# Second graph layer: the first row tile's exponential is turned ahead of the last tile's two products, and its low part stands amid the features' low parts

## What was changed

On TensorE the first step's ten transposes (`turn_exp1(0)`) are issued after the product of block 7 with row tile 8, ahead of the two products of row tile 9; the second step's transposes (`turn_exp1(1)`) then wait for two products' sums fewer to have left PSUM. On VectorE the second five of the features' low parts move from behind the last product's bias to behind the last but one's, and the first step's low part (`rest_exp1(0)`), which came after all products' biases and the third step's scores, comes right behind the first five.

```diff
@@ TensorE
+            def turn_exp1(r):
+                n_dst = rows[r % NT]
+                e.wait_ge(S.exp1, r + 1)
+                if r == 0:
+                    e.wait_ge(S.rowsT, 4 * NP)
+                if r == 1:
+                    e.wait_ge(S.res1, XLS1 - 2)
+                if r >= 2:
+                    e.wait_ge(S.et_lo, r - 1)
...
             for p, step in enumerate(order1):
                 gemm1(p)
...
                         last.then_inc(S.rows_turned, 1)
-            def turn_exp1(r):
...
-                if r == 1:
-                    e.wait_ge(S.res1, XLS1)
...
+                if step == (BLOCKS1 - 1, NT - 2):
+                    turn_exp1(0)
...
-            turn_exp1(0)
             for r in range(ROWS1):
                 if r + 1 < ROWS1:
                     turn_exp1(r + 1)
@@ VectorE
-                if step[0] == BLOCKS1 - 1 and step[1] in (8, 9):
-                    for s in range(5 * (step[1] - 8), 5 * (step[1] - 7)):
+                if step == (BLOCKS1 - 1, NT - 2):
+                    for s in range(HT):
+                        rest_xl_first(s)
+                    rest_exp1(0)
+                if step == (BLOCKS1 - 2, NT - 1):
+                    for s in range(HT, NT):
                         rest_xl_first(s)
             leaky1(2)
...
-            rest_exp1(0)
             for r in range(ROWS1):
                 if r + 2 < ROWS1:
                     least1(r + 2)
```

More of the change, by code:

```diff
@@ L924, in gemm1 @@
                 last.then_inc(S.gemm1, 1)
+            def turn_exp1(r):
[7 more added lines that the diff above has]
+                    e.wait_ge(S.et_lo, r - 1)
+                for s in range(NT):
+                    m = rows[s]
+                    last = e.transpose(turn1[r % 2][0:m, s, 0:n_dst], slot1(r)[0:n_dst, s * P:s * P + m],
+                                       ident[0:n_dst, 0:n_dst])
+                last.then_inc(S.turned1, 1)
             e.wait_ge(S.kept0, ROWS0)
@@ L1700, in recip1 @@
                 e.reciprocal(to, to).then_inc(S.recip1, 1)
[L1702 to L1706, removed]
             def h_stats(i):
@@ L1745, in one_more_edge, with rest_exp1 @@
                                        op0=ALU.mult, op1=ALU.add).then_inc(S.lc1, 1)
+            def rest_exp1(r):
+                w = rows[r % NT]
+                e.wait_ge(S.et_hi, r + 1)
+                e.tensor_tensor(et_lo[r % 2][:, :, 0:w], turn1[r % 2][:, :, 0:w], et_hi[r % 2][:, :, 0:w].bitcast(F32),
+                                ALU.subtract).then_inc(S.et_lo, 1)
             scored = DOTS1_EARLY
```

## The program it belongs to

```python
xl = (x @ W1).reshape(n, heads, out_ch)          # 1250 x 4 x 256
alpha_src = jnp.einsum('nhc,hc->nh', xl, a_src)
alpha_dst = jnp.einsum('nhc,hc->nh', xl, a_dst)
e = jax.nn.leaky_relu(alpha_src[src] + alpha_dst[dst], 0.2)
m = jax.ops.segment_max(e, dst, num_segments=n)
e = jnp.exp(e - m[dst])
s = jax.ops.segment_sum(e, dst, num_segments=n)
alpha = e / (s[dst] + 1e-16)
out = jax.ops.segment_sum(xl[src] * alpha[:, :, None], dst, num_segments=n)
...
h = relu(layer_norm(out)) + (x @ Wr1 + br1)      # the residual product
```

## Where the time went without the edit

| | before |
|---|---|
| median of 3 runs | 1194.26 us (1192.18 to 1196.44) |
| profiled execution: its own time | 1192.1 us |
| profiled execution: span | 1190.3 us |
| mean granted TensorE clock | 0.976 |
| TensorE (PE) busy | 1085.8 us, 91% |
| VectorE (DVE) busy | 993.9 us, 84% |
| ScalarE (ACT) busy | 654.5 us, 55% |
| GpSimd (POOL) busy | 145.4 us, 12% |

### Profiler output for the unedited kernel

One profiled execution on the slowest core, in us unless ns is written; L12 is line 12 of the kernel. 1 busy time (PEld: TensorE's weight loads), 2 busy tenths in 40 slices (PEclk: granted clock), 3 DMA queues, 4 the chain that ended last, 5 costly groups with the idle time before them and its releaser, 6 DMA issues.

```text
span 1190.3 us, 20787 instructions
## 1 busy us (share of the span) xinstructions
PE 1085.8 (91%) x7873; PEld 910.2 (76%) x7873; DVE 993.9 (84%) x1698; ACT 654.5 (55%) x1070; POOL 145.4 (12%) x155
## 2 busy tenths in 40 slices
PE   6887679988898898799999999999989999999996
PEld 3443556666666666699999899999978888788885
DVE  6988999999999999894884799999797765277864
ACT  6444989999899999422200377676712311232431
POOL 1000000000000000000036021020500025321111
PEclk9999879999999999999999999999989999999998
DMA  3011302020202110653045510204052024245111
GB/s 140 27 62 47 130 2 87 1 88 1 87 5 84 38 55 7 219 176 126 28 142 195 208 43 2 80 1 142 2 177 67 28 78 168 78 147 177 67 64 50
DMA packets 39858, 98.94 MB, mean 83 GB/s; under 512 B 4467, under 2 KB 17147, under 8 KB 39765
## 3 DMA queue, kind: packets, MB, share of 16 engines
q1 hardware_dynamic: 39766, 97.66, 24.1%
HBM read 70.74 MB, written 26.90 MB: 82 GB/s over the span
## 4 chain that ended last, share of the span: by engine, by line
PE 59%; DVE 25%; issue 10%; ACT 3%; DVEq 1%; DMA 1%; POOL 0%; SPq 0%; POOLq 0%; ACTq 0%
PE psum L1005 13%; PE psum L922 13%; PE psum L970 12%; DVE R L1539 12%; PE psum L1033 9%; DVE R L1525 6%; PE psum L701 3%; PE psum L955 3%; PE psum L986 1%; ACT R L1154 1%; PE psum L805 1%; PE psum L1016 1%; ACT R L1170 1%; DVE LC L1503 1%; DVE R L1401 1%
## 5 line engine op out<-in xcount | busy, mean ns | idle before, releaser
L864 PE MATMUL psum<-ident,R 128*128 128x128 f32 (+3 forms) x1200 | 161.0, 284 | 45.1 <-ACT R L1154 44.9
L864 PEld LDWEIGHTS psum<-ident,R 128*128 128x128 f32 (+3 forms) x1200 | 130.7, 144 | 86.8 <-ACT R L1154 74.2
L1539 DVE CUSTOM_DVE_ANT_0 R<-R,LC 128x1250 f32<-128x1250 f32 x120 | 176.0, 1468 | 0.0
L1154 ACT ACTIVATE R<-R,row_max 128x1250 f32<-128x1250 f32 x120 | 161.4, 1345 | 5.2 <-DVE row_max L1539 4.0
L878 PE MATMUL psum<-R 128*64 128x256 f32 (+3 forms) x1200 | 149.5, 388 | 0.0
L1170 ACT COPY R<-psum 128x1280 f32<-128x1280 f32 x120 | 143.3, 1194 | 1.5 <-PE psum L864 1.5
L922 PE MATMUL psum<-w_hi,x1T_hi 128*128 128x256 f32 (+1 forms) x480 | 136.3, 284 | 2.7 <-issue 1.6
L922 PE MATMUL psum<-w_lo,x1T_hi 128*128 128x256 f32 (+1 forms) x480 | 135.0, 281 | 0.0
L922 PE MATMUL psum<-w_hi,x1T_lo 128*128 128x256 f32 (+1 forms) x480 | 134.9, 281 | 0.0
L1525 DVE SCALAR_TENSOR_TENSOR R<-R 128x1250 f32<-128x1250 f32 x80 | 122.5, 1532 | 0.0
L1986 POOL TENSOR_TENSOR rstd<-rstd,minus_half 128x1 f32<-128x1 f32 (+1 forms) x40 | 30.5, 763 | 712.2 <-DVE rstd L1552 712.2
(11 more groups left out here) (223 smaller groups left out, 2569.8 us busy)
## 6 DMA issues: line engine op xcount, KB each, us to landing
R<-rows_spill SPq DMA_DIRECT2D x20, 625.0 KB, 5.2
rowbuf<-rows_spill SPq DMA_DIRECT2D x14, 625.0 KB, 5.3
lc_spill<-LC SPq DMA_DIRECT2D x9, 625.0 KB
LC<-lc_spill SPq DMA_DIRECT2D x9, 625.0 KB, 5.8
res_spill<-colbuf SPq DMA_DIRECT2D x36, 128.0 KB, 2.4
R<-res_spill SPq DMA_DIRECT2D x9, 512.0 KB, 3.4
R<-in_x_dram SPq DMA_DIRECT2D x1, 3456.0 KB
res_spill<-R SPq DMA_DIRECT2D x9, 384.0 KB
```

Source lines behind the costliest of these rows:

```text
L864: last = e.transpose(turn0[r % 2][0:m, s, 0:n_dst], ring[0:n_dst, r % RING0, s * P:s * P + m], ident[0:n_dst, 0:n_dst])
L1154: e.activation(ring[0:m, r % RING0, :], ring[0:m, r % RING0, :], ACT.Exp, bias=row_max[0:m, r % RING:r % RING + 1], scale=-1.0, accum_out= ...
L1539: e.tensor_tensor_reduce(slot, slot, LC[0:m, i, :], 1.0, MIN_CEILING, ALU.add, ALU.min, row_max[0:m, r % RING:r % RING + 1]).then_inc(S.le ...
```

## A guess before measuring

TensorE was taken to bound the stage before and after. Of 3.6 us won at the seam, a third of a chance of losing up to 1.7 us left about 3.2 us: 1191.0 us, range 1188.6 to 1193.6.

## On the chip

New time over old: 0.9978, so close to no change.

| | before | after |
|---|---|---|
| median time | 1194.94 us (22 runs) | 1191.95 us (22 runs) |
| ratio | | 0.9978, 95% interval 0.9969 to 0.9986 |
| profiled execution: span | 1190.3 us | 1192.6 us |
| mean granted TensorE clock | 0.976 | 0.976 |
| TensorE busy | 1085.8 us | 1086.8 us |

The change makes the kernel faster by 0.22%, 2.6 us of 1194.94 (1.7 to 3.7 by the interval; the two medians alone differ by 2.99 us, which lies inside it). The profiled execution is longer than that of before, though. So the spans can't be compared as they stand: the seam that the change touches has to be cut out of them. Its start is taken as the first matmul of the product of block 6 with row tile 9, or in the changed order the first transposes, which stand just before it; its end is the end of the second step's 30 attention matmuls.

The account below looks back on a forecast made before the run.

Parts of the forecast that it names:

- the second 30 matmuls: At the seam, in the second step's attention matmuls on TensorE: they start at 681.1 instead of 684.66, 3.6 us won.
- What is won at the seam is kept to the end: After the seam: TensorE is busy for all of 170 us from 690 to 860 us, so the gain should last.
- VectorE's order sets the second step: At the seam: scores of steps 2 and 3 stay ahead of the second low part, moving up only about 1.5 us.
- The stall and the slow matmuls: At the seam on TensorE: 2.80 us standing still and 30 matmuls at clock 0.67, worth 2.8 + 1.7 = 4.5 us.
- The second low part: On VectorE at the seam: starts at about 679.7 instead of 681.17 and is done by 681.1.
- The third of a chance that the short waits bring the low clock back: Around the third step's transposes: two short waits, about 1.1 us, may lower the clock, losing up to 1.7 us.
- The way to the other side: Transposes amid the products delay their sums, low clock enters VectorE's order: a microsecond or two lost, about 1195.5 us; slower 0.06.

## Looking back

### Why the prediction was right

The forecast was 1191.0 us, about 3.2 us less than before (3.6 us if TensorE's clock stayed full, with a third of a chance that it would not). The timed ratio of 0.9978 (0.9969 to 0.9986) is 2.6 us. In the traces the seam, which is the stretch from the last row tile's two products (with the ten transposes that now stand ahead of them) to the end of the second step's 30 matmuls, fell from 19.48 to 16.33 us, by 3.15 us. The measured time, 1191.95 us, is 0.95 us above the forecast; 0.7 us of that lies in the kernel before, which took 1194.26 us in the 3 runs that the forecast counts from and 1194.94 in the 22 of the comparison.

- **The main cause of the gain** is that the first step's low part went into VectorE's idle time, which the transposes ahead of the last products made possible. Two things follow from it. TensorE's stall of 2.8 us ahead of the first 30 attention matmuls closed, and with it went the low clock behind it. And VectorE reached the second step's low part 1.46 us earlier, which is what the second 30 matmuls wait for in the changed kernel. With the stall of the kernel before merely filled by matmuls nobody reads, and VectorE's order untouched, the seam shrank from 19.48 to 17.99 us, by 1.5 us (ratio 0.9986, 0.9974 to 0.9997): that is the clock's share. The other 1.66 us, down to the 16.33 us of the change, are VectorE's: with the second low part delayed again, by one more score pass in the changed kernel, the second 30 started 14.03 us after the seam's start, and with the 3.86 us that they take at the full clock the seam would be an estimated 17.89 us, no better than with the filled stall alone.

- **What is won at the seam is kept to the end**, as forecast: from the end of the second step to the end of the span all six profiled kernels took 501.8 to 502.7 us. TensorE is busy for all of the 170 us from 690 to 860 us.

- **The closed stall is not itself the gain; VectorE's order sets the second step**: this step of the forecast held. The stall and the slow matmuls cost 4.5 us together, and 3.15 came back. The second low part moved by 1.46 us, forecast 1.5. With one more score pass of VectorE ahead of it in the changed kernel, the second 30 matmuls started 1.56 us later and ran at the low clock, and the kernel was as slow as before (ratio 0.9999, 0.9985 to 1.0014).

- **The term that was mis-sized** is the second 30 matmuls, forecast to come 3.6 us earlier and to last as long as before. They started 12.47 us after the seam's start where the forecast makes it 12.33 (681.1 - 668.77 in the times of the trace before), 0.14 us late. And they took 3.86 us in the chain of waits, not 3.60: in the kernel before they began at 684.41 us, 0.24 us before the transposes ahead of them had ended (the two lines below, from its timeline); behind a wait there is no such overlap. 3.56 - 0.14 - 0.26 is 3.16, the 3.15 measured.

```profile
683.40 1.25 PE L955 MATMUL psum<-ident,R 128*128 128x128 f32 x10
684.41 0.36 PE L970 MATMUL psum<-xl_hi_even,et_hi 128*128 128x256 f32 x1
```

- **That 3.15 us lie so close to the forecast's 3.2 is luck.** The 3.2 was a mean over a full and a low clock; for the full clock, which came, the forecast was 3.6, 0.45 us too much. Its sum also slips twice: a third of up to 1.7 us off 3.6 leaves about 3.0, not 3.2, and 4.5 less 3.6 leaves 0.9 us of waits, not 1.1 (0.63 + 0.33 = 0.96 us were measured).

- **The third of a chance that the short waits bring the low clock back** did not come true in the profiled execution: waits of 0.63 and 0.33 us, and the clock stayed at 1.00. It was a real risk, though: with the first wait at 2.19 us the second 30 matmuls ran at a mean of 0.67 and took 5.32 us.

- **The way to the other side**, that the transposes hold up the products, is half true. In the changed kernel the last product ends 1.09 us later than before, counted from the seam's start, but VectorE, at work until then, comes to it without a wait, so nothing is lost. Where VectorE kept its old order, the same transposes made the stall grow to 3.93 us and the seam by 1.1 us. VectorE's new order without the earlier transposes lost 3.2 us, by another way: TensorE waited 5.27 us for the last bias.

What stays open: each seam was read in one profiled execution of its kernel. That the low clock comes at this seam in every execution of the kernel before is not shown; three other kernels with waits of over 2 us here had it too. Each of these waits also had transposes beside it, and no run tells apart what the idle time and what the transposes do to the clock.

### What to carry to other kernels

A stall is not worth its own length: ask what the next piece of work waits for, and by how much that moves. Here 2.8 us of stall were closed; 1.5 us came back through the clock and 1.7 us through the other engine's order, which had idle time just ahead of it. Treat a reordering across two engines as one change: here, moved on one engine alone, the same work made a longer wait (3.93 or 5.27 us for 2.8).

### What the runs showed of the hardware

- TensorE's granted clock fell behind short waits: to a mean of 0.67 over 30 matmuls behind a stall of 2.8 us (kernel before), behind 3.93 us (TensorE's order changed alone), and behind 2.19 and 0.33 us with ten transposes between them (one more score pass on VectorE in the changed kernel). Behind 5.27 us (VectorE's order changed alone) ten transposes ran at 0.50. Behind 0.63 and 0.33 us in the changed kernel it stayed at 1.00, and so it did in the kernel before with its stall filled by 23 matmuls that nobody reads.
- These matmuls lost less than half their speed at the low level, 1.2 GHz. The first two lines below, from TensorE's timeline of the kernel before, are two neighbouring matmuls of 256 columns, 0.22 us apart; at the full clock, 2.4 GHz, of the kernel after they are 0.12 us apart (681.02 and 681.14). The slowdown is so a factor of about 1.8. Over the 30 it is 5.34 us for 3.85 (the same 30 behind the filled stall), because about the first eleven and the last three of them stand 0.12 us apart, at the full clock.

```profile
679.83 0.41 PE L970 MATMUL psum<-xl_hi_even,et_hi 128*128 128x256 f32 x1
680.05 0.41 PE L970 MATMUL psum<-xl_lo_even,et_hi 128*128 128x256 f32 x1
```
```profile
681.02 0.28 PE L972 MATMUL psum<-xl_lo_even,et_hi 128*128 128x256 f32 x1
681.14 0.28 PE L972 MATMUL psum<-xl_hi_even,et_lo 128*128 128x256 f32 x1
```

The Trainium skill ("TensorE: Matmul & The Clock Gate", section "Wait — 56ns, not 53.3ns?") states that back-to-back matmuls of N columns start N / 1.2 GHz apart at the low level and N / 2.4 GHz plus about 2.5 ns at the full one. For 256 columns an estimate from this is 0.213 and 0.109 us; the low spacing agrees with this trace (a mean of 0.214 us from 679.83 to 682.61), the full one is 0.01 us longer here (0.120 us from 681.02 to 684.02).
